# Quantised attention: when and where the value matrix is scaled

**Profile.** How to read it: one execution, slowest core, us unless ns; L and a number is a source line. 1 busy time by engine, 2 the same in 40 slices (tenths; PEclk the granted TensorE clock), 3 DMA queues, 4 the chain that set the end, 5 groups by cost and what they waited for, 6 DMA issues and landing times. The chain is left out here.

```text
span 657.4 us, 9812 instructions; the slowest of 8 cores (648.6 to 657.4 us)
## 1 busy us (share of the span) xinstructions
PE 542.8 (83%) x3489; PEld 364.7 (55%) x3489; DVE 464.6 (71%) x897; ACT 306.0 (47%) x498; POOL 193.3 (29%) x106
## 2 busy tenths in 40 slices
PE   3897899999988998188598675788689966999888
PEld 2365566555556676026466454666667623788624
DVE  3579868854599999588499785697658565786051
ACT  1225342431334453209589774799536374443021
POOL 0344533241245564137400247200033243000000
PEclk9899999999999999557799997798879995799899
DMA  8946436976255774346709975300140102940000
GB/s 236 300 153 175 135 94 148 319 227 213 72 135 162 220 207 121 102 127 176 224 12 239 241 194 136 128 2 1 32 173 1 64 1 68 307 189 1 1 1 3
DMA packets 66232, 87.79 MB, mean 134 GB/s; under 512 B 5580, under 2 KB 54027, under 8 KB 65928
## 3 DMA queue, kind: packets, MB, share of 16 engines
q1 hardware_dynamic: 66184, 87.17, 45.9%
HBM read 70.96 MB, written 16.19 MB: 133 GB/s over the span
## 5 line engine op out<-in xcount | busy, mean ns | idle before, releaser
L1059 PE MATMUL kv_ps<-kv_wp,kv_cp 128*125 128x512 f32 x576 | 152.5, 411 | 12.3 <-DVE kv_cp L894 11.0
L1279 DVE CUSTOM_DVE_ANT_0 qa_t<-qa_ps,key_scale 112x1024 f32<-112x1024 f32 x96 | 112.5, 1192 | 29.9 <-PE qa_ps L1202 29.7
L1059 PEld LDWEIGHTS kv_ps<-kv_wp,kv_cp 128*125 128x125 f32 x576 | 104.6, 191 | 41.9 <-issue 16.7
L1379 ACT ACTIVATE qa_r<-qa_t,qa_bias,q_scale 112x2048 f16<-112x2048 f32 (+1 forms) x48 | 98.2, 2046 | 18.6 <-DVE qa_bias L1290 18.3
L1202 PE MATMUL qa_ps<-key_int,q_block 128*112 128x512 bf16 x192 | 68.3, 445 | 20.3 <-PEq L799 9.3
L958 POOL TENSOR_TENSOR kv_cp<-kv_ct,kv_cp 128x1000 fp32r<-128x1000 f32 x23 | 54.6, 2378 | 96.5 <-ACT kv_cp L991 96.5
L1185 POOL TENSOR_TENSOR qa_vh<-place,v_over 128x1536 f16<-128x1536 f32 (+1 forms) x16 | 53.3, 3351 | 87.7 <-PE qa_pv_ps L1228 58.8
L908 DVE TENSOR_TENSOR kv_kv<-kv_ps,kv_bias 125x512 f32<-125x512 f32 x96 | 63.8, 674 | 19.0 <-PE kv_ps L1059 18.7
L1228 PE MATMUL qa_pv_ps<-qa_rT,qa_vh 128*128 128x112 f16 x752 | 55.8, 223 | 19.5 <-POOL qa_vh L1185 13.1
L1214 PEld LDWEIGHTS qa_pt<-qa_ident_h,qa_r 112*128 112x128 f16 x752 | 49.1, 105 | 35.6 <-ACT qa_r L1379 16.0
L1214 PE MATMUL qa_pt<-qa_ident_h,qa_r 112*128 112x112 f16 x752 | 58.3, 226 | 10.3 <-ACT qa_r L1379 8.5
(11 more groups left out here) (327 smaller groups left out, 829.0 us busy)
## 6 DMA issues: line engine op xcount, KB each, us to landing
kv_ct<-in_ctxT SPq DMA_DIRECT2D x24, 500.0 KB, 6.8
v_dram<-kv_kv SPq DMA_DIRECT2D x24, 448.0 KB
place<-v_dram SPq DMA_DIRECT2D x14, 768.0 KB, 6.7
key_scale<-in_L1w SPq DMA_DIRECT2D x4, 1536.0 KB, 10.9
key_scale<-scales_dram SPq DMA_DIRECT2D x12, 437.5 KB
key_scale<-scales_dram SPq DMA_DIRECT2D x11, 448.0 KB
place<-in_L1w SPq DMA_DIRECT2D x2, 1536.0 KB, 18.0
place<-in_L3w SPq DMA_DIRECT2D x2, 1536.0 KB, 17.1
```

Source lines behind the costliest of these rows:

```text
L1059: last = pe.matmul(self.ps[0:CH, m % KV_BANKS, :], self.cp[:, q % 2, x, k, c * CH:(c + 1) * CH], self.wp[:, y, k, :], start=((k, x, y) == ...
L1279: dve.tensor_tensor_reduce(out=t[:, piece % TSLOTS, at:at + m], in0=ps[:, n % 2, 0:m], in1=core.key_scale[0:TR, u * UNIT:u * UNIT + m], sc ...
L1379: act.activation(r[:, piece % RSLOTS, 0:m], t[:, piece % TSLOTS, 0:m], ACT.Exp, bias=bias[:, i % 2:i % 2 + 1], scale=core.q_scale[:, i:i + ...
```

**Starting point.**

| | us |
|---|---|
| time, median of 3 runs (lowest, highest) | 659.71 (656.97, 660.08) |
| profiled execution: its own time | 659.23 |
| its span on the slowest core (the 8 cores: 648.6 to 657.4) | 657.4 |
| TensorE matmul / VectorE / ScalarE / GpSimd busy in the span | 542.8 / 464.6 / 306.0 / 193.3 |
| first instruction of the attention stage | 278.54 |
| bias (L1290) of tile 0, 2, 4, 5, 6, 7 | 295.53, 341.11, 384.07, 411.64, 435.13, 453.10 |
| last products with the values | 469.3 |
| VectorE busy of 10 us, at 315 / 355 / 375 / 405 us | 2.73 / 9.88 / 6.08 / 3.35 |
| DMA share and rate, 355 to 365 us | 0.96, 244 GB/s |
| `place<-v_dram`: median from issue to landing, 768 KB / 576 KB | 6.7 / 4.3 |

**Computes.**

```python
def _fq_sym(x, axis):
    s = jnp.max(jnp.abs(x), axis=axis, keepdims=True) / 127.0
    s = jnp.maximum(s, 1e-08)
    q = jnp.clip(jnp.round(x / s), -127.0, 127.0) * s
    ...
q = (x @ Wq + bq).reshape(1, B * N, H, hd)
kv = (cond @ Wkv + bkv).reshape(1, -1, 2, H, hd)      # 12,000 rows
...
q = _fq_sym(q, axis=-1)
k = _fq_sym(k, axis=-1)
v = _fq_sym(v, axis=2)                                # over all rows
attn = jnp.einsum('bhqd,bhkd->bhqk', q, k)
attn = jax.nn.softmax(attn.astype(jnp.float32), axis=-1)
attn = _fq_unsigned(attn, axis=-1)
out = jnp.einsum('bhqk,bhkd->bhqd', attn, v)
```

**Modification.** The first stage loads the first half's pieces 0 and 1 at its block 23, and ends with the elementwise maximum alone. The attention stage turns it with two TensorE transposes, reduces it along the free axis, does the scale arithmetic on 2 columns, and spreads the inverse over the partitions by two more transposes. GpSimd makes the first half's values as before. It then makes the second half's, in 12 pieces of 8 chunks, into a small buffer, from which they are stored as fp16 in DRAM (`vh_next`); when all are stored, the queue goes on to the second half's keys and scales, and then loads the finished values over the first half's as tile 3's products allow. The loads for the layers behind (`wp`, `bp`, and those of `load_ahead`) come after that.

```diff
+        if n == QC * NG - 4:
+            sp.wait_ge(core.weights_read.sem, core.weights_read.at(len(batches_of("L1"))))
+            for k in range(2):
+                last = ((k + 1) * VPART * KROW - 1) // BLOCK
+                for b in (last - 1, last):
+                    sp.wait_ge(self.v_stored[b % 2], 32 * (b // 2 + 1))
+                load_values(core, sp, 0, k)
...
-            dve.tensor_tensor(self.vmax[:, 0, :], self.vmax[:, 0, :], self.vmax[:, 1, :], ALU.max).then_inc(sem["vtop"], 1)
-        if n == NTICK - 1:
-            dve.wait_ge(sem["vtop"], NG + 2)
-
-            link(dve.tensor_scalar(core.v_scale[:, :], self.vtop[:, :], INV127, 1e-8, ALU.mult, ALU.max))
-            link(dve.reciprocal(core.v_over[:, :], core.v_scale[:, :]))
-            link(dve.tensor_scalar(core.v_over[:, :], core.v_over[:, :], STEP, None, ALU.mult))
-            link(dve.tensor_scalar(core.v_scale[:, :], core.v_scale[:, :], 1.0 / STEP, None, ALU.mult))
+            dve.tensor_tensor(core.v_most[:, :], self.vmax[:, 0, :], self.vmax[:, 1, :], ALU.max).then_inc(sem["vtop"], 1)
...
-        if n == NTICK - 2:
-            pool.wait_ge(sem["vtop"], NG + 1)
-            pool.partition_all_reduce(self.vtop[:, :], self.vmax[:, 0, :], 128, bass.bass_isa.ReduceOp.max)\
-                .then_inc(sem["vtop"], 1)
...
-VPART = 12
-NVP = -(-NKC // VPART)
+VPART, NEXTPART = 12, 8
+NVP, NNEXT = -(-NKC // VPART), -(-NKC // NEXTPART)
+
+
+def chunk_rows(c):
+    return min(KROW, KEYS - c * KROW)
+
+
+def load_values(core, sp, half, k, part=None):
+
+    part = part or VPART
+    c0, c1 = k * part, min((k + 1) * part, NKC)
+    full = min(c1, KEYS // KROW)
+    dims = slice(half * 128, (half + 1) * 128)
+    place = core.values_in[part][k % 2]
+    src = core.dram["v"][c0 * KROW:full * KROW, dims].rearrange("(c p) d -> p c d", p=KROW)
+    sp.dma_start(place[:, 0:full - c0, :], src).then_inc(core.v_loaded[part][k % 2], 16)
+    if full < c1:
+        sp.dma_start(place[0:chunk_rows(full), full - c0, :], core.dram["v"][full * KROW:KEYS, dims])\
+          .then_inc(core.v_loaded[part][k % 2], 16)
+
+
+def values_loaded(core, eng, k, part):
+
+    n = -(-NKC // part)
+    eng.wait_ge(core.v_loaded[part][k % 2], 16 * (k // 2 + 1 + (k == n - 1)))
 
...
-            def values(half, k):
-                n = half * NVP + k
-                if n >= 2:
-                    sp.wait_ge(sem["qa_v_ready"], n - 1)
-                dims = slice(half * 128, (half + 1) * 128)
-                c0, c1 = k * VPART, min((k + 1) * VPART, KEYS // KROW)
-                src = dram["v"][c0 * KROW:c1 * KROW, dims].rearrange("(c p) d -> p c d", p=KROW)
-                sp.dma_start(vst[:, n % 2, 0:c1 - c0, :], src).then_inc(v_loaded[n % 2], 16)
-                if k == NVP - 1:
-                    sp.dma_start(vst[0:rows(NKC - 1), n % 2, c1 - c0, :], dram["v"][c1 * KROW:KEYS, dims])\
-                      .then_inc(v_loaded[n % 2], 16)
+            def store_next(k):
+                sp.wait_ge(sem["qa_next_ready"], k + 1)
+                c0, c1 = k * NEXTPART, min((k + 1) * NEXTPART, NKC)
+                full = min(c1, KEYS // KROW)
+                sp.dma_start(dram["vh_next"][:, c0:full, :], core.values_next[k % 2][:, 0:full - c0, :])\
+                  .then_inc(next_stored[k % 2], 16)
+                if full < c1:
+                    p = rows(full)
+                    sp.dma_start(dram["vh_next"][0:p, full, :], core.values_next[k % 2][0:p, full - c0, :])\
+                      .then_inc(next_stored[k % 2], 16)
+
+            def load_next(k):
+                sp.wait_ge(sem["qa_pv"], (TILES - 1) * NU + (min((k + 1) * VPART, NKC) - 1) // UCH + 1)
+                c0, c1 = k * VPART, min((k + 1) * VPART, NKC)
+                full = min(c1, KEYS // KROW)
+                sp.dma_start(vh[:, c0:full, :], dram["vh_next"][:, c0:full, :]).then_inc(vh_loaded[k], 16)
+                if full < c1:
+                    p = rows(full)
+                    sp.dma_start(vh[0:p, full, :], dram["vh_next"][0:p, full, :]).then_inc(vh_loaded[k], 16)
 
             sp.dma_start(same_head[:, :], dram["same_head"]).then_inc(sem["qa_rows"], 16)
-            for k in range(NVP):
-                values(0, k)
-            sp.dma_start(core.wp[:, :, :], dram["L2_wp"]).then_inc(signal(core, "pj_loaded").sem, 16)
-            sp.dma_start(core.bp[:, :], dram["L2_bp"]).then_inc(signal(core, "pj_loaded").sem, 16)
-            values(1, 0)
-            load_ahead(core, sp)
+            for k in range(2, NVP):
+                sp.wait_ge(sem["qa_v_ready"], k - 1)
+                load_values(core, sp, 0, k)
+            sp.wait_ge(sem["qa_v_ready"], NVP)
+            for k in range(NNEXT):
+                if k >= 2:
+                    sp.wait_ge(sem["qa_next_ready"], k - 1)
+                load_values(core, sp, 1, k, NEXTPART)
+                if k:
+                    store_next(k - 1)
+            store_next(NNEXT - 1)
+            sp.wait_ge(next_stored[0], 16 * (NNEXT // 2))
+            sp.wait_ge(next_stored[1], 16 * (NNEXT // 2) + 16)
             for u in range(NU):
 
                 sp.wait_ge(sem["qa_maxed"], (TILES - 1) * NU + u + 1)
@@ -1165,28 +1199,34 @@
                 at = slice(u * UNIT, u * UNIT + width(u))
                 sp.dma_start(core.key_int[:, at], dram["key_int"][:, at]).then_inc(other_loaded[u % 4], 16)
                 sp.dma_start(core.key_scale[0:TR, at], spread(dram["scales"][HH:H2, at], 0, QT)).then_inc(other_loaded[u % 4], 16)
-            for k in range(1, NVP):
-                values(1, k)
-            sp.wait_ge(sem["qa_v_ready"], HALVES * NVP)
+            for k in range(NVP):
+                load_next(k)
+            sp.dma_start(core.wp[:, :, :], dram["L2_wp"]).then_inc(signal(core, "pj_loaded").sem, 16)
+            sp.dma_start(core.bp[:, :], dram["L2_bp"]).then_inc(signal(core, "pj_loaded").sem, 16)
+            load_ahead(core, sp)
             load_weights(core, sp, "L2")
 
         @block.gpsimd
         def _(pool):
-            for n in range(HALVES * NVP):
-                half, k = divmod(n, NVP)
-
-                pool.wait_ge(v_loaded[n % 2], 16 * (n // 2 + 1 + n // NVP * (n % 2) + ((n + 1) % NVP == 0) * (n % 2)))
-                c0, c1 = k * VPART, min((k + 1) * VPART, NKC)
-                if half:
-
-                    pool.wait_ge(sem["qa_pv"], (TILES - 1) * NU + (c1 - 1) // UCH + 1)
+            def scaled(half, k, part, place, given, ready):
+                c0, c1 = k * part, min((k + 1) * part, NKC)
+                full = min(c1, KEYS // KROW) - c0
                 over = core.v_over[:, half * 128:(half + 1) * 128]
-                full = min(c1, KEYS // KROW) - c0
-                last = pool.tensor_tensor(vh[:, c0:c0 + full, :], vst[:, n % 2, 0:full, :], spread(over, 1, full), ALU.mult)
+                last = pool.tensor_tensor(place[:, 0:full, :], given[:, 0:full, :], spread(over, 1, full), ALU.mult)
                 if full < c1 - c0:
                     p = rows(NKC - 1)
-                    last = pool.tensor_tensor(vh[0:p, NKC - 1, :], vst[0:p, n % 2, full, :], over[0:p], ALU.mult)
-                last.then_inc(sem["qa_v_ready"], 1)
+                    last = pool.tensor_tensor(place[0:p, full, :], given[0:p, full, :], over[0:p], ALU.mult)
+                last.then_inc(ready, 1)
+
+            pool.wait_ge(sem["qa_v_over"], 1)
+            for k in range(NVP):
+                values_loaded(core, pool, k, VPART)
+                scaled(0, k, VPART, vh[:, k * VPART:, :], core.values_in[VPART][k % 2], sem["qa_v_ready"])
+            for k in range(NNEXT):
+                values_loaded(core, pool, k, NEXTPART)
+                if k >= 2:
+                    pool.wait_ge(next_stored[k % 2], 16 * (k // 2))
+                scaled(1, k, NEXTPART, core.values_next[k % 2], core.values_in[NEXTPART][k % 2], sem["qa_next_ready"])
 
         @block.tensor
         def _(pe):
@@ -1218,12 +1258,15 @@
             def products(i, u):
                 n = i * NU + u
                 pe.wait_ge(sem[("qa_even_out", "qa_odd_out")[n % 2]], n // 2 + 1)
-                if i % TILES == 0:
-                    pe.wait_ge(sem["qa_v_ready"], i // TILES * NVP + (chunks(u)[-1]) // VPART + 1)
+                if i == 0:
+                    pe.wait_ge(sem["qa_v_ready"], chunks(u)[-1] // VPART + 1)
+                if i == TILES:
+                    for k in range(chunks(u)[0] // VPART, chunks(u)[-1] // VPART + 1):
+                        pe.wait_ge(vh_loaded[k], 32 if k == NVP - 1 else 16)
                 if u == 0 and i >= 2:
                     pe.wait_ge(sem["qa_out"], i - 1)
                 if u == 0 and i == 1:
-                    pe.wait_ge(sem["qa_vcol_out"], 1)
+                    pe.wait_ge(sem["qa_v_top"], 1)
...
+            for k in range(KC):
+                last = pe.transpose(pv[:, 1, k * 128:(k + 1) * 128], core.v_most[:, k * 128:(k + 1) * 128], core.ident[:, :])
```

(60 more changed lines are left out.)

**Estimate beforehand.** The prediction took eight attention tiles of about 18 us each, VectorE nearly full; tile 4's later keys eat the early 12 us. +11 us at tile 4 and -15 us in tiles 5 and 6 gave -4 us: 656 us, range 647 to 664.

**Outcome.** New time over old: 1.0115, so slower.

The changed kernel takes 666.61 us (median of 4 runs, 665.43 to 667.97) where the kernel before takes 658.34 us (median of 4, 656.68 to 660.08): ratio 1.0115, 95% interval 1.0087 to 1.0144, slower by 7.6 us at the 658.34 us of before (the medians alone differ by 8.3 us). The profiled execution took 667.1 us; its slowest core spans 665.3 us, the other seven 652.1 to 662.5 us.

What follows compares the result with a forecast made beforehand.

Steps and rivals of the forecast that it cites:

- The start: Opening of the quantised attention: without the all-reduce it opens 4.8 us earlier, net -2.9 us after tile 0's new work.
- the new work in tile 0: Tile 0 of the attention: the new transposes, reduction and copy cost an estimated 1.9 us.
- 9.5 us gained in tile 1: Tile 1: TensorE's 5.4 + 2.4 us waits for GpSimd, with the slow clock beside them, taken as -9.5 us.
- When the key loads start: Queue before tile 4: key loads stand behind the second half's twelve pieces and stores, which end near 358 us.
- Two pieces: Second half's values: loading and multiplying two pieces should take about 6.8 us, running from 312 us.
- How long the key loads take: Before tile 4: 8.5 MB of keys need 35 us at 244 GB/s; tile 4's bias near 395 us, +11 us.
- Tiles 5 and 6: Waits for GpSimd go: tile 4's bias to tile 7's takes 54 us instead of 69 us, -15 us.
- The sum: Whole attention: +11 us to tile 4's bias and -15 us in tiles 5 and 6 give -4 us.
- strongest way to slower: Second-half loads and stores disturb each other, hold the queue until 368 us, delay tile 4's keys; about 666 us; slower 0.16.

**Why the prediction was wrong.**

The prediction gave 656 us (647 to 664 us), a gain of about 4 us; the kernel took 666.6 us, a ratio of 1.0115.

**Main cause.** Tile 4 cannot score before the second half's keys are loaded over the first's. In the changed kernel those loads stand in the one queue behind the loading, scaling and storing of the second half's values, and are issued at 357.2 us instead of 341.5 us (median of the cores; 360.9 us instead of 343.0 us on the slowest), although tile 3 starts to free their places about 9 us earlier than before (tile 2's bias at 332.32 us instead of 341.11 us on the slowest core). TensorE then waits 19.67 us for the first key scale. That it is the hold was shown without any of the value work: in a kernel that leaves the second half's values out (its tiles 4 to 7 multiply with the first half's), in 638.5 us, a bare wait that held the key loads by 18.8 us moved tile 4's bias by about 19 us and the time by 21.3 us. And with the bytes left as they are, the kernel with its key loads placed between the pieces took 659.0 us, 0.9977 of the kernel before on the same chip, where the changed kernel stands at 1.0115.

**The start (right in direction, its terms off).** The forecast had the attention open 4.8 us earlier, 1.9 us lost again to the new work in tile 0, and 9.5 us gained in tile 1. On the slowest cores the attention opened 3.2 us earlier (275.35 us against 278.54 us) and tile 0's bias came 3.0 us earlier (292.56 us against 295.53 us), so the new work cost 0.2 us; in the median of the cores it was 5.7 and 5.9 us. That the net of 2.9 us was met on the slowest cores is luck. TensorE's waits for the first half's values, 5.4 + 2.4 us, were gone, but from tile 0's bias to tile 2's only 5.8 us were gained, not 9.5: tile 2's bias came 8.8 us earlier, not 12. With the start alone changed the kernel took 648.8 us against 660.7 us of the kernel before on that chip, a ratio of 0.9807. In the whole change none of this reached the end, since tile 4 waited for keys: that part was foreseen.

**When the key loads start (right).** The second half's stores were to end near 358 us. The key loads began at 357.2 us in the median and at 360.9 us, 2.9 us late, on the slowest core. Two pieces took about 7.6 us on that core, where 6.8 us was put for them.

**How long the key loads take (the step that failed).** The forecast put 8.5 MB at 244 GB/s, 35 us, and 2 us to the bias: 395 us. The trace of the kernel before already had the whole duration, from the first load at 343.0 us to tile 4's bias at 384.1 us: 41.1 us. After the change it was 42.0 us in the median and 44.8 us on the slowest core; without second-half values it was 43.3 us in the median. Bytes over rate leaves out the start. On the slowest core of the changed kernel the DMA engines moved 9 GB/s from 361 to 363 us and 129 GB/s from 363 to 365 us, and only then 230 GB/s and more. The first four units of 1024 keys (0.72 MB each, 3.0 us at 244 GB/s) were issued within 6 us, and none was used before 369.1 us, 8.2 us after the first issue. The next ten came every 3.2 us on average, and from the eleventh unit's scores at 401.28 us to the bias it was another 4.4 us: together 44.8 us. So tile 4's bias came at 405.7 us on the slowest core, not at 395 us: 2.9 us from the later start and 7.8 us from the duration. With 41 us in its place the forecast would have been 660 us, still 7 us too low: what is left is the later start, the slowest core's 3.8 us above 41 us, and 1.1 us in the step that follows.

**Tiles 5 and 6 (right).** The forecast was 15 us less from tile 4's bias to tile 7's; it was 13.9 us on the slowest core (55.1 us against 69.0 us). Values ready in advance do take their wait away. Against the kernel with the start alone (65.7 us in the median against 54.2 us), they gain about 11.5 us here and cost 26.5 us in front of tile 4 (399.1 us against 372.6 us).

**The sum.** Slowest core against slowest core: +21.6 us to tile 4's bias, -13.9 us to tile 7's, together +7.7 us, close to the 7.6 us that were measured. The forecast had +11 and -15. Its strongest way to slower was a queue held until 368 us that delays tile 4's keys one for one, at 666 us, and it gave 0.16 to slower. The mechanism is the one that was found, but that the number fits is luck: the queue was held until 360.9 us, not 368 us, and the rest of the way to 405.7 us was the duration of the loads, which it had at 37 us as well.

Of the Trainium skill, DMA: Bandwidth & Descriptors, "Rules for kernel authors", says to issue a DMA early, compute, and wait for it late. The traces agree: issued at 330.9 us, as tile 3 frees the places (the kernel without second-half values), the key loads left tile 4's bias at 375.0 us; issued 26.3 us later, in the changed kernel, they left it at 399.1 us, about 24 us later.

Not settled: why the slowest core lost more (7.7 us to tile 7's bias) than the median core (2.1 us). The slow cores of the changed kernel's profiled execution began their key loads at 360.7 to 361.0 us and needed 42.3 to 44.8 us, the others began at 355.1 to 357.4 us and needed 39.7 to 42.2 us; the late ones had already opened the attention at 274.6 to 275.8 us, the others at 270.5 to 273.7 us. What makes a core a late one was not tried. Nor is the median core's small loss typical: its span was 654.6 us in this execution and 658.6 to 662.0 us in the other three of the changed kernel, against 653.5 us in the profiled execution of the kernel before.

**What to carry to other kernels.**

Work that is moved forward into idle time also moves in the queue: ask which load, needed first, now stands behind it, and give that load its place by when it is needed. When a phase of loads is delayed, take its duration whole from the trace of the kernel before, first issue to first use behind the last load (here 41 us), and not bytes over rate (35 us). Key loads in a queue of their own were not tried. And try the halves of a change alone: here one half gives 1.9% and the other takes more than that back.

**What the runs showed of the hardware.**

**VectorE waits out a GpSimd instruction when both of its inputs are in SBUF.** The bias (L1352), one element a row, takes 0.22 us as a rule and up to 3.48 us at times. Each long one ends with the GpSimd multiplication that runs beside it: over all 8 cores of the changed kernel 13 of the 64 took 0.88 to 3.40 us, and each of these ended within 0.02 us of one. Timelines of the changed kernel, and then of the one with the start alone:

```profile
287.70 6.83 POOL L1215 TENSOR_TENSOR qa_vh<-place,v_over 128x1536 f16<-128x1536 f32 x2 [1.84 <-DMA place<-v_dram]
...
292.56 1.99 DVE L1352 SCALAR_TENSOR_TENSOR qa_bias<-qa_top,q_minus,log_step 112x1 f32<-112x1 f32 x1
```

```profile
376.62 3.48 DVE L1345 SCALAR_TENSOR_TENSOR qa_bias<-qa_top,q_minus,log_step 112x1 f32<-112x1 f32 x1
...
376.65 6.86 POOL L1209 TENSOR_TENSOR qa_vh<-place,v_over 128x1536 f16<-128x1536 f32 x2 [15.52 <-DMA place<-v_dram]
```

287.70 + 6.83 = 294.53 us and 292.56 + 1.99 = 294.55 us; the first of the two multiplications joined in the last row ends near 376.65 + 3.43 = 380.08 us, the bias at 380.10 us. In the key stage the same holds of the running maximum of the values, with GpSimd's multiplication of the keys by their inverse scales beside it:

```profile
261.16 2.64 DVE L921 TENSOR_TENSOR kv_vmax<-kv_vmax,kv_va 125x1024 f32<-125x1024 f32 x1
...
260.78 1.94 POOL L965 TENSOR_TENSOR kv_k<-kv_kv,kv_rs 125x1024 f16<-125x1024 f32 x1 [4.98 <-DVE kv_rs L937]
```

GpSimd ends at 262.72 us and the maximum at 263.80 us, 1.08 us later, although it started at 261.16 us; the pairs at 253.87 and 254.25 us and at 267.47 and 267.78 us end 1.07 and 1.08 us apart as well. Its mean in the page is 2.41 us over 24 of them. The scores (L1341), with one input in PSUM, keep their 1.22 us whether GpSimd works or not. The Trainium skill, SBUF — State Buffer, "Who interferes with whom", says that a VectorE instruction with two SBUF inputs contends with a GpSimd instruction that reads SBUF, for a pair of ports that works as an exclusive lock. The trace agrees by the coincidences above; no run was made to test it by itself.

**TensorE's clock after the wait.** In the changed kernel the granted clock was 0.50 of 2.4 GHz, the level of 1.2 GHz, from 355 to 365 us, when TensorE had nothing to do, and still 0.50 from 395 to 405 us, with TensorE busy for 8.42 us of 10. Two score matmuls took 1.07 us there and 0.52 us before the wait. While the keys came about 3 us apart, from 365 to 405 us, the granted clock of the windows of 10 us lay between 0.50 and 0.73; from 405 to 415 us it was 0.92. Ten of tile 4's twelve scores waited for a key scale, so over most of tile 4 the keys set the pace and not the clock. The second and the last did not wait: at the end, with TensorE nearly full at 1.2 GHz, the clock may have cost something. From the eleventh unit's scores to the bias it took 4.4 us (401.28 to 405.67 us), and in the kernel before, at a granted clock of 1.00, 3.9 us (380.19 to 384.07 us); no run separates it.
